# Three small attentions and an MLP, from four staged passes to one stream over (attention, batch)

**Trace summary.** The page is one execution under the profiler, slowest core; times in us unless marked ns, Lnnn a source line. Parts: engine busy times, 40 slices in busy tenths (PEclk is TensorE's granted clock), DMA queues, the critical chain, the costliest instruction groups (busy, mean ns, idle before and its releaser), DMA issues.

```text
span 2237.4 us, 42976 instructions
## 1 busy us (share of the span) xinstructions
PE 2017.5 (90%) x13256; PEld 1669.9 (75%) x13256; DVE 1450.5 (65%) x3765; ACT 1264.6 (57%) x3416; POOL 572.5 (26%) x691
## 2 busy tenths in 40 slices
PE   7989859869887899999899999689999989999977
PEld 5545545546456689999799999578899978899966
DVE  4566668667666566666666666656666666666664
ACT  4567728646653466666466665336666646666631
POOL 2000020012002243334343333214333334333320
PEclk7697977788798899999999999899999999999999
DMA  5110024014101110010010010100100100100000
GB/s 155 39 40 1 1 66 98 19 34 122 37 8 52 55 39 20 19 38 20 19 39 19 19 37 20 45 16 20 39 19 19 38 20 20 38 19 19 24 1 20
DMA packets 58418, 76.54 MB, mean 34 GB/s; under 512 B 6033, under 2 KB 51361, under 8 KB 58274
## 3 DMA queue, kind: packets, MB, share of 16 engines
q1 hardware_dynamic: 58274, 74.83, 11.8%
HBM read 48.59 MB, written 1.05 MB: 22 GB/s over the span
## 4 chain that ended last, share of the span: by engine, by line
PE 55%; DVE 5%; ACT 3%; issue 3%; DVEq 0%; POOL 0%; ACTq 0%
PE PS L1314 16%; PE PS L1330 8%; PE PS L1343 8%; PE PS L1252 7%; PE PS L1227 7%; PE PS L1241 4%; PE PS L847 2%; PE PS L1300 1%; DVE vr_lo L1625 1%; ACT hf L864 1%; ACT vr_hi L1423 1%; DVE gb_lo L888 1%; DVE nmaxb L1657 1%; PE PS L1348 1%; ACT shared L1445 0%
## 5 line engine op out<-in xcount | busy, mean ns | idle before, releaser
L631 ACT ACTIVATE pr<-sm,nmax 128x256 f32<-128x256 f32 x512 | 254.1, 501 | 66.6 <-DVE nmax L702 66.6
L1445 ACT ACTIVATE shared<-PS,nmaxb 128x257 f32<-128x257 f32 x512 | 238.7, 473 | 78.9 <-DVE nmaxb L1657 78.6
L1537 POOL TENSOR_TENSOR shared<-shared,rsb 128x512 f32<-128x512 f32 x256 | 267.0, 1043 | 0.0
L1431 ACT ACTIVATE pT_hi<-PS 128x512 fp32r<-128x512 f32 x256 | 153.2, 599 | 159.3 <-PE PS L1241 158.1
L549 PE MATMUL PS<-ident,pr 128*128 128x128 f32 x1024 | 197.9, 324 | 12.2 <-ACT pr L631 9.7
L1535 POOL TENSOR_TENSOR p_key<-shared,rsb 128x2 f32 (+1 forms) x256 | 49.8, 194 | 555.8 <-DVE rsb L1662 555.8
L1636 DVE TENSOR_TENSOR pT_lo<-PS,pT_hi 128x512 fp32r<-128x512 f32 x256 | 175.1, 684 | 23.0 <-ACT pT_hi L1431 23.0
L1657 DVE TENSOR_REDUCE nmaxb<-PS 128x2 f32<-128x514 f32 x256 | 175.7, 686 | 6.9 <-PE PS L1227 6.7
L536 PE MATMUL PS<-k_st,q_st 32*128 32x256 f32 (+1 forms) x512 | 148.9, 378 | 28.3 <-DVE smul L711 16.6
L549 PEld LDWEIGHTS PS<-ident,pr 128*128 128x128 f32 x1024 | 126.5, 160 | 60.3 <-issue 33.7
L1330 PE MATMUL PS<-pT_hi,vr_hi 128*128 128x256 f32 x512 | 156.2, 305 | 12.7 <-DVE vr_lo L1625 9.7
(11 more groups left out here) (236 smaller groups left out, 6009.2 us busy)
## 6 DMA issues: line engine op xcount, KB each, us to landing
stage_k<-in_wk SPq DMA_DIRECT2D x32, 256.0 KB, 3.5
stage_v<-in_wv SPq DMA_DIRECT2D x32, 256.0 KB, 4.4
stage_q<-in_wq SPq DMA_DIRECT2D x32, 256.0 KB, 4.2
stage_o<-in_wo SPq DMA_DIRECT2D x32, 256.0 KB, 2.8
q_st<-q_hi SPq DMA_DIRECT2D x48, 128.0 KB, 2.6
q_st<-q_lo SPq DMA_DIRECT2D x48, 128.0 KB, 2.6
k_st<-k_hi SPq DMA_DIRECT2D x48, 128.0 KB, 2.7
k_st<-k_lo SPq DMA_DIRECT2D x48, 128.0 KB, 2.7
```

Source lines behind the costliest of these rows:

```text
L631: e = nc.scalar.activation(pr[:, i % 4, qt * S:(qt + 1) * S], sm[:, i % 3, qt * S:(qt + 1) * S], ACT.Exp, bias=nmax[:, i % 4, qt:qt + 1], ...
L1445: e = nc.scalar.activation(pb[:, sl, qt, 0:S + 1], PS[:, 2 * (s % 2) + qt, 0:S + 1], ACT.Exp, bias=nmaxb[:, sl, qt:qt + 1], accum_out=sumb ...
L1537: nc.gpsimd.tensor_tensor(pb[:, sl, :, 0:S], pb[:, sl, :, 0:S], rsb[:, sl, :].unsqueeze(2).to_broadcast([P, 2, S]), ALU.mult).then_inc(nor ...
```

**Old kernel.**

| | before |
|---|---|
| median of 3 runs | 2219.87 us |
| the profiled execution's own time | 2239.23 us |
| its span in the trace | 2237.4 us |
| TensorE matmul busy | 2017.5 us (90%) |
| VectorE busy | 1450.5 us (65%) |
| ScalarE busy | 1264.6 us (57%) |
| GpSimd busy | 572.5 us (26%) |
| mean granted TensorE clock | 0.93 |

**Task.**

```python
# layer 0: 32 heads of width 8, each group of 4 query heads shares one K and V head, additive mask
q = x @ Wq + bq;  k = ctx @ Wk + bk;  v = ctx @ Wv + bv
attn = softmax(q_h @ k_h.T / sqrt(8) + mask)
x = layer_norm(concat_h(attn @ v_h) @ Wo + bo + x) * gamma + beta
# layer 1: 16 heads of width 16, mask multiplied, then -10000 where it is 0
h = layer_norm(x) * s1 + b1
x = x + attention(q=h, k=h, v=h, ltor_mask) @ w_ao + b_ao
h = layer_norm(x) * s2 + b2
x = x + attention(q=h, k=ctx, v=ctx, cross_mask) @ w_co + b_co
h = layer_norm(x) * s3 + b3
x = x + gelu_tanh(h @ w1 + b_1) @ w2 + b_2
# layers 2, 3 (big): two cross attentions on ctx and an MLP each
```

**Change tried.** The four small blocks, the start-up block and the norms between them become one block with one list of steps. A step is a unit; the 256 units are ordered by (attention, batch). What was done for four batches at once is done for one batch at a time, and each piece (turn of ctx or x or the normalised rows, projection of q, k, v, output projection) is a "misc" job of one PSUM bank (bank 7), put into a fixed step among other batches' units: TensorE in step s, VectorE in s + 1, ScalarE and GpSimd in s + 2. The statistics' roots, the normalisation and the low parts of the splits go to GpSimd. The scores of two units are issued alternately from different partition rows, into four PSUM banks instead of two. The multiplied mask is applied in place in PSUM, and exp overwrites its input. The value products of four heads of one batch go to four groups of 32 columns, so that the output lies where the projection needs it: the placing matmuls are gone, as the rows of the output weights are loaded in the matching order. The MLP's first half runs beside the end of the units. The numbers of mask, exp, transpose, copy and value instructions per unit stay. The core of the diff:

```diff
+    UNIT = [(n, m, k, c) for n, (a, b) in enumerate(BLK) for m in range(2) for k in range(GRP[a]) for c in range(4)]
...
+    NVW = 3
...
+    def additive(u):
+        return u < NMUL
+
+    def stack_rows(u):
+
+        n, m, k, c = UNIT[u]
+        if HDS[BLK[n][0]] == 8:
+            return k, slice(32 * c, 32 * c + 32)
+        return 2 * k + c // 2, slice(64 * (c % 2), 64 * (c % 2) + 64)
+
...
+    LX, LT, LC, LV = 2, 3, 4, 5
...
+    MISC = [("c", 0, 0), ("x", 0, 0), ("k", 0, 0), ("q", 0, 0), ("bv", 0, 0), ("v", 0, 0)]
+    N_PRE = len(MISC)
+    PRE_BANK = (7, 0, 1, 2, 3, 5)
+    for ob in range(NOB):
+        e = OB_LAST[ob]
+        for eng, at, what in (("v", 3, "recip"), ("p", 3, "spread"), ("pe", 5, "rx"), ("a", 6, "oc"), ("v", 7, "of"),
+                              ("a", 8, "oh"), ("p", 8, "ol")):
+            put(eng, e + at, what, ob)
+
+    slot = {}
+    taken = set()
+
+    def place(job, s):
+
+        while s in taken:
+            s += 1
+        taken.update((s, s + 1))
+        slot[job] = s
+        return s
+
+    def window_free(n):
+
+        return LAST[n - NVW] + LV + 1 if n >= NVW else 0
+
+    NORM_AT, WSPLIT_AT = {}, {}
+    s0 = 0
+    for b in range(1, B):
+        for kind in ("c", "x", "k", "q", "v"):
+            s0 = place((kind, 0, b), max(s0, window_free(blk(0, b))) if kind == "v" else s0) + 2
+    WSPLIT_AT[1] = s0 + 2
+    for a in range(3):
+        for b in range(B):
+            so = place(("o", a, b), LAST[blk(a, b)] + 10)
+            NORM_AT[a, b] = so + 2
+            st = place(("h", a + 1, b), so + (12 if a == 0 else 7))
+            if a < 2:
+                sq = place(("q", a + 1, b), st + 4)
+                sk = place(("k", a + 1, b), sq + 2)
+                if b == 0:
+                    place(("bv", a + 1, 0), sk + 1)
+                sv = place(("v", a + 1, b), max(sk + 2, window_free(blk(a + 1, b))))
...
+    for j, s in slot.items():
+        put("pe", s, "misc", j)
+        put("v", s + 1, "evac", j)
+        if j in SI:
+            put("a", s + 2, "split", j)
+            put("p", s + 2, "split", j)
+
...
+    MLP_W1 = {0: [258, 260, 262, 263, 264, 265, 267, 268], 1: list(range(278, 286))}
+    MLP_W2 = {0: [270, 271], 1: [287, 288]}
...
+            def stacks(n):
+                a, b = BLK[n]
+                if n >= 2:
+                    sp.wait_ge(score_done, LAST[n - 2] + 1)
+                for kind in "kq":
+                    sp.wait_ge(sp_lo, SI[kind, a, b] + 1)
+                    for g in range(4):
+                        r = slice(32 * g, 32 * g + 32)
+                        for e in range(2):
+                            if kind == "q":
+                                dst, src = q_st[e:P:2, n % 2, g], q_hl[r, n % 2].rearrange("p y m n -> p y (m n)")
+                            else:
+                                dst = k_st[e:P:2, n % 2, g]
+                                src = k_hl[r, n % 2, e].rearrange("p m n -> p (m n)").unsqueeze(1).to_broadcast([32, 2, 2 * S])
+                            sp.dma_start(dst.rearrange("p m n -> p (m n)").bitcast(F32),
+                                         src.bitcast(F32)).then_inc(stack_ld[n % 2][g], 16)
+
...
+            def scores(u):
+                for x in (u, u + 1):
+                    n, m, k, c = UNIT[x]
+                    g, rows = stack_rows(x)
+                    if m == 0:
+                        t.wait_ge(stack_ld[n % 2][g], 64 * (n // 2 + 1))
+                if u >= 4:
+                    t.wait_ge(max_done, u - 2)
+                else:
+                    t.wait_ge(misc_free, N_PRE)
+                for qt in range(2):
+                    for x in (u, u + 1):
+                        n, m, k, c = UNIT[x]
+                        g, rows = stack_rows(x)
+                        mm = nc.tensor.matmul(PS[:, x % 4, qt * S:(qt + 1) * S], q_st[rows, n % 2, g, m, qt * P:(qt + 1) * P],
+                                              k_st[rows, n % 2, g, m, :], start=True, stop=True)
+                        if qt == 1:
+                            mm.then_inc(score_done, 1)
+
+            def values(u):
+
+                n, m, k, _ = UNIT[u]
+                a, b = BLK[n]
+                ob = 2 * n + m
+                if k == 0 and m == 0:
+                    t.wait_ge(misc_free, MI["v", a, b] + 1)
+                if k == 0 and ob >= 1:
+                    t.wait_ge(oc_done, ob)
+                for x in range(u, u + 4):
+                    wait_evac(t, ("t", x))
+                for tt in range(2):
+                    for x in range(u, u + 4):
+                        c = x - u
+                        mm = nc.tensor.matmul(PS[32 * c:32 * c + 32, 6, 0:S],
+                                              v_win[:, n % NVW, tt, window(x):window(x) + 32], pt[:, x % 8, tt * S:(tt + 1) * S],
+                                              start=(k == 0 and tt == 0), stop=(k == GRP[a] - 1 and tt == 1))
+                mm.then_inc(pv_done, 1)
+
...
+            for s in range(STEPS):
+                if s < NU and s % 2 == 0:
+                    scores(s)
+                i = s - LT
+                if 0 <= i < NU:
+                    w = ("t", i)
+                    take_turn(w)
+                    t.wait_ge(exp_done, i + 1)
+                    for tt in range(2):
+                        for qt in range(2):
+                            mm = nc.tensor.transpose(turn_bank(w)[:, tt * S + qt * P:tt * S + (qt + 1) * P],
+                                                     W[:, i % 6, qt * S + tt * P:qt * S + (tt + 1) * P], ident[:])
+                    mm.then_inc(turn_done, 1)
+                i = s - LV
+                if 0 <= i < NU and i % 4 == 3:
+                    values(i - 3)
+                for w in due["pe"].get(s, ()):
+                    if w[0] == "rx":
+                        ob = w[1]
+                        take_turn(w)
+                        t.wait_ge(spread, ob + 1)
+                        for qt in range(2):
+                            mm = nc.tensor.transpose(turn_bank(w)[:, qt * P:(qt + 1) * P], rspread[:, ob % 2, qt, :], ident[:])
+                        mm.then_inc(turn_done, 1)
+                    elif w[0] == "misc":
+                        misc(w[1])
...
+            def split(j):
+                i = SI[j]
+                kind, a, b = j
+                n = blk(a, b)
+                a_.wait_ge(misc_free, MI[j] + 1)
+                if kind == "h":
+                    a_.wait_ge(misc_full, last_reader(j) + 1)
+                elif kind in "qk" and n >= 2:
+                    for g in range(4):
+                        a_.wait_ge(stack_ld[n % 2][g], 64 * (n // 2))
+                nc.scalar.activation(split_dst(j)[0], hf[:, i % 2, :].rearrange("p (t n) -> p t n", t=2),
+                                     ACT.Copy).then_inc(sp_hi, 1)
+
...
+                    nc.scalar.activation(pt[:, i % 8, :], turn_bank(("t", i)), ACT.Copy).then_inc(ev_a, 1)
...
+                    for qt in range(2):
+                        e = nc.scalar.activation(W[:, i % 6, qt * S:(qt + 1) * S], W[:, i % 6, qt * S:(qt + 1) * S], ACT.Exp,
+                                                 bias=nmax[:, i % 4, qt:qt + 1], scale=-1.0,
+                                                 accum_out=sums[:, ob % 4, qt, col:col + 1])
+                    e.then_inc(exp_done, 1)
...
+            def evac(j):
+                kind, a, b = j
+                ps = misc_bank(j)
+                v.wait_ge(misc_full, MI[j] + 1)
+                if j in SI and SI[j] >= 2:
+                    v.wait_ge(sp_lo, SI[j] - 1)
+                if kind in "cx":
+                    nc.vector.tensor_copy(hf[:, SI[j] % 2, :], ps).then_inc(misc_free, 1)
+                elif kind == "h":
+                    for dt in range(DT):
+                        c = slice(dt * S, (dt + 1) * S)
+                        x = nc.vector.tensor_scalar(hf[:, SI[j] % 2, c], ps[:, c], vcol(LN_COLS[a][0], dt), vcol(LN_COLS[a][1], dt),
+                                                    ALU.mult, ALU.add)
+                    x.then_inc(misc_free, 1)
+                elif kind in "qk":
+                    for m in range(2):
+                        c = slice(m * S, (m + 1) * S)
+                        if kind == "q":
+                            x = nc.vector.tensor_scalar(hf[:, SI[j] % 2, c], ps[:, c], vcol(f"s{a}_bq", m), 1.0 / sqrt(HDS[a]),
+                                                        ALU.add, ALU.mult)
+                        else:
+                            x = nc.vector.tensor_scalar(hf[:, SI[j] % 2, c], ps[:, c], vcol(f"s{a}_bk", m), None, ALU.add)
+                    x.then_inc(misc_free, 1)
...
+                    xr = X[:, 2 * b:2 * b + 2, :].rearrange("p r d -> p (r d)")
+                    v.wait_ge(xb_ready, XB_I[a, b] + 1)
+                    nc.vector.tensor_tensor(xr, ps, xr, ALU.add).then_inc(misc_free, 1)
+
...
+                if s < NU and not additive(s):
```

(205 more changed lines are left out.)

1120 lines of the change are left out of this document (560 added, 560 removed).

**Outcome.** Run time went down by 6.7%.

The kernel after the change takes 2070.5 us (median of 4 runs, 2070.03 to 2075.54) against 2218.23 us (median of 4, 2213.72 to 2229.33): ratio 0.9332, 95% interval 0.9294 to 0.937, so 147.7 us less. The prediction was 2115 us with a range of 2055 to 2175.

What follows compares the result with a forecast made beforehand. The prediction took VectorE to limit the units at full clock. It summed 150 us from removed gaps, minus 85 us of moved work, plus 40 us from the clock, to 105 us less: 2115 us, range 2055 to 2175.

Steps and rivals of the forecast that it cites:

- 45 us for the stream: Inside the joined stream: 85 us of moved work on VectorE, set against 40 us back from half-clock stretches.
- The unit-free gaps go: First 740 us: 227 us without exp become 77, about 27 before the first unit and 50 after the last; 150 less.
- The forecast's own pieces: Exp-free time before: start-up, 59 us around first norms, 48 between second and third attention, 86 of last projection, norm, MLP.
- three streams: Units of the kernel before run about 38 to 275, 334 to 470 and 518 to 654 us, some 513 us.
- The end: After the last unit: about 50 us remain, where the final norm and second MLP half cannot hide.
- At full clock VectorE is the limit: Masked attentions: two maxima of 0.42 us and one product of 0.69 us, 1.5 us before small instructions, limit each unit.
- the paired scores bring little: Unit streams: issuing scores in pairs gains little where VectorE limits; no time was given for it.
- The gaps' work comes back as 85 us on VectorE inside the stream.: Joined stream: some 70 misc tiles leaving PSUM, 48 us, plus statistics and output scaling, an estimated 85 us on VectorE.
- 40 us for half-clock stretches that go.: Streams: half-clock stretches following a pause go when TensorE never pauses, 40 us back; the first, after the start, stays.
- The slower way: Stream: waits on GpSimd's chains open holes, clock stays half, about 100 us more, 2320 us; chance of slower 0.05.

**Why the prediction was right in its range and short by 45 us.**

The kernel became 147.7 us faster (2218.2 to 2070.5 us), where 105 us were forecast. The main cause is the one that the forecast named: one stream over all attentions took out the time in which no unit ran, 259 us in the trace before and 93 us after, and the work done in it found room beside the units, whose own stretch stayed as long (481 and 484 us). The forecast fell short because it had the wrong engine setting the pace of the units: TensorE paced them and not VectorE, and the change took work off TensorE. With the scores unpaired and all else as changed, the kernel takes 2129.4 us, so the pairing alone is worth 58.9 of the 147.7 us; the other 88.8 us are all the rest of the change together, by subtraction.

The forecast was 150 us for the gaps, less 45 us for the stream (85 us of moved work, 40 us given back by the clock), and nothing for the pairing. Measured it is 166 us for the gaps and 58.9 us for the pairing, which leaves 77 us lost in the stream: 166 + 59 - 77 = 148.

Step by step:

- **"The unit-free gaps go: 227 us become 77, 150 us less."** Near. The forecast's own pieces, 38, 59, 48 and 86 us, add up to 231 us (and its three streams to 509 us, not 513). From exp to exp the trace before has 259 us, the one after 27.0 us before the first exp and 66 us behind the last: 166 us less. The end was taken 16 us too short (50 us forecast): the last batch's output projection, its norm on GpSimd and the second MLP half follow one another there.
- **"At full clock VectorE is the limit", so that "the paired scores bring little".** Wrong, and the step that failed. It added VectorE's durations in the masked attentions (0.42 + 0.42 + 0.69 us), found them near the unit time, 1.4 us as read in the first attention, and stopped there, without the same sum for TensorE. A stretch at full clock of the first attention had TensorE busy 29.31 of 30 us and VectorE 24.10; one of the third had 19.28 of 20 against 17.24. The durations also overlap: the second maximum of a pair starts 0.35 us after the first although each is shown as 0.42 us, so the sum overstates VectorE. Two score matmuls of a unit held TensorE for 0.43 us; alternated with those of the next unit, from other partition rows, four hold it for 0.52 us, and over the kernel the score matmuls fell from 148.9 to 69.4 us of TensorE's time. The Trainium skill, TensorEngine Tiling (Array Packing), Overview, says that for a contraction of at most 64 rows the array can be split into tiles that work independently, for up to twice the rate. The trace agrees: twice the matmuls in 0.52 instead of 0.43 us, 1.65 times the rate, and the same duration of 0.50 us for four of 32 rows as for four of 64.
- **Placing of outputs.** Not in the sum at all, though its 55.4 us of TensorE work went. Dummy matmuls of 51.0 us put back in their place cost 20.5 us.
- **"The gaps' work comes back as 85 us on VectorE inside the stream."** The work moved as said, but no run shows the 85 us by themselves. What is known is the net of the stream: with the scores unpaired the kernel was 88.8 us faster than before, 77 us less than the gaps gave, where the forecast took off 45 us. These 77 us hold the moved work and the holes, less what the clock and the placing gave.
- **"40 us for half-clock stretches that go."** Not measured by itself, and an estimate comes near it. In the trace before, the clock was at half for about 183 of the 509 us of the streams. Two executions of the kernel before, 2208.06 us at a mean granted clock of 0.946 and 2241.15 us at 0.929, put the price at 0.41 us for each us at half clock. At the medians the kernel was at half clock for about 260 us before and 160 us after, which gives some 41 us, but some 25 us of them came only with the pairing. When 40 idle transposes after the first scores of each half were added to the kernel before, it gained 10 us net (ratio 0.9951, 0.9914 to 0.9987), the transposes' own cost paid. And the change brought new pauses.
- **The slower way, in-order waits on GpSimd's chains opening holes in every batch.** The mechanism is there, at a smaller size. In the first attention each batch's norm and second norm keep GpSimd busy for 16 to 19 of 30 us; the small copy that spreads the reciprocals queues behind them, TensorE waits 22.1 us for it in all, VectorE waits 11.4 us before its statistics, and the clock falls in each hole (0.71, 0.78, 0.86). Moving the second norm four steps later took the kernel to 2031.2 us, 39.3 us less.

So errors of opposite sign met: too little for the gaps (16 us) and nothing for the pairing (58.9 us) and the placing (20.5 us), against a stream that lost 77 us net where 45 us were allowed, with holes worth 39.3 us that the sum left out. That 2115 us lay within 14 us of the 2129.4 us of the change without pairing is luck in part. The two savings on TensorE were measured one at a time, and their sum is not shown.

Not the cause: the four score banks. Unpaired, with the lead cut to two units as in the old kernel, the time moved by 1.8 us.

**What to carry to other kernels.**

Before naming the pacing engine, take the busy share of every engine from a full-clock stretch of the stage, and what each of them waited for; a sum of one engine's durations that comes near the unit time proves nothing, since neighbours overlap. Scores of small heads that sit on different partition rows should be issued in alternation; it cost two more banks here and gave 58.9 us. In a static stream, lay long chains of a helper engine so that its short, urgent jobs never queue behind them: four steps of delay were worth 39.3 us here, more than a quarter of the whole change.

**What the runs showed of the hardware.**

- Matmuls with 32 or 64 contraction rows overlap when neighbours lie on different partition rows: two of one unit or four of two units in 0.50 us at full clock (the next instruction 0.43 or 0.52 us after their start), and 0.79 us for either number at half clock (at 114.49 us in the trace after, at 59.97 us in the one before).
- Tiny GpSimd operations are not tiny in time. One inverse square root of a 128x2 tile by three Newton steps is 14 operations, 0.20 us each and 0.28 us apart, 4 us in all. GpSimd timeline of the kernel after:

```profile
95.27 0.20 POOL L923 TENSOR_TENSOR newt<-rstd 128x2 f32<-128x2 f32 x1
95.54 0.20 POOL L925 TENSOR_TENSOR newt<-newt,vareps 128x2 f32<-128x2 f32 x1
```

- Idle fp32 transposes of the identity raise the granted clock by themselves. In the block of 120 of them in the first norm of the kernel before, with nothing else on TensorE, it was 0.50 from 281 to 287 us and 1.00 from 290 to 297 us. With 40 after the first scores of each half it was 0.96 from 38 to 95 us instead of 0.50.
- A higher mean clock alone is no gain: with every pause filled it rose from 0.93 to 0.961 in the profiled executions, and the kernel was 13 us slower.
- The executions of one kernel differ by the clock: 2208.06 us at a mean of 0.946 and 2241.15 us at 0.929, about 0.41 us more for each us more at half clock (an estimate from these two).
